# A routed scatter on one NeuronCore: the memset that GpSimd ran between chunks of indirect DMAs is taken out

### What does this kernel compute?

```python
# layer 0: depthwise conv, norm over channels, routing to 8 experts, residual
x = dwconv7x7(input) + dw_bias                     # input (32, 128, 56, 56); T = 32*56*56 tokens
xf = layernorm(x).reshape(T, C)                    # C = 128
topv, topi = top_k(xf @ Wg + bg, 2); wts = softmax(topv)
order = argsort(-wts[:, 0])                        # tokens by priority
cap = int(1.25 * T / 8)                            # slots of each expert
slot = where(pos < cap, expert * cap + pos, 8 * cap)
buf = zeros((8 * cap + 1, C)).at[slot].set(xf[order], each row twice)        # the scatter
h = gelu(einsum('ecd,edf->ecf', buf[:-1], W1) + b1); y = einsum('ecf,efd->ecd', h, W2) + b2
moe = (y_with_a_zero_row[slot] * gate).sum over the two choices              # the gather
x = input + xf_as_image + layer_scale * moe_as_image
# layer 1: attention along H and W, then a 3x3 convolution 128 -> 128, batch norm, silu
out = silu(bn(conv3x3(x * a_w * a_h)))
```

### Which lines change?

The constant, the buffer, the semaphore, the function and its one call go. GpSimd runs the index copy and the load of the next chunk right behind the last indirect DMA of a chunk. All else stays.

```diff
-LULL = 3000
...
         zero = sb("zero", [128, 1], U32)
-        lull, rested = sb("lull", [128, LULL]), sem("rested")
...
-            def rest(n):
-
-                if n > 0:
-                    pool.wait_ge(rested, n)
-                pool.memset(lull[:], 0.0).then_inc(rested, 1)
-
...
                     for j in range(CHK):
                         for c in range(2):
                             pool.indirect_dma_start(
                                 out=xe[:, :], out_offset=bass.IndirectOffsetOnAxis(ap=index[ch][:, c, j:j + 1], axis=0),
                                 in_=chunk[ch][:, j * C:(j + 1) * C], in_offset=None,
                                 bounds_check=DROP - 1, oob_is_err=False).then_inc(scattered[ch], 16)
-                    rest(n)
                     if ch == 0 and not first:
```

### What does the profiler show before the change?

One profiled execution on the slowest core, in us unless ns is written; L12 is line 12 of the kernel. 1 busy time (PEld: TensorE's weight loads), 2 busy tenths in 40 slices (PEclk: granted clock), 3 DMA queues, 4 the chain that ended last, 5 costly groups with the idle time before them and its releaser, 6 DMA issues. The chain is left out here.

```text
span 7414.6 us, 68952 instructions
## 1 busy us (share of the span) xinstructions
PE 5211.3 (70%) x20564; PEld 2836.6 (38%) x20564; DVE 2362.6 (32%) x4527; ACT 1454.0 (20%) x3608; POOL 3555.6 (48%) x3625
## 2 busy tenths in 40 slices
PE   9999991027777778777779932666666666666669
PEld 5656591014434334334345521333332333333234
DVE  0022279801111111111112223444443444444343
ACT  2233364002222222222223310000000000000001
POOL 0000000077887887887860057556554555545440
PEclk9999995558888888888889965788777877777779
DMA  8877698223333222222222232333344665645460
GB/s 172 183 191 195 170 269 288 74 82 98 98 91 94 81 74 82 76 76 77 77 60 67 67 116 72 90 91 91 89 86 80 90 92 86 89 81 87 79 61 31
DMA packets 840382, 770.16 MB, mean 104 GB/s; under 512 B 594480, under 2 KB 668172, under 8 KB 836050
## 3 DMA queue, kind: packets, MB, share of 16 engines
q1 hardware_dynamic: 666322, 466.30, 22.9%
q0 software_dynamic: 109312, 198.40, 17.1%
q10 hardware_dynamic: 64512, 102.79, 4.0%
HBM read 440.11 MB, written 385.75 MB: 111 GB/s over the span
## 5 line engine op out<-in xcount | busy, mean ns | idle before, releaser
L1108 PE MATMUL cp<-padded,taps_o 128*128 128x448 f32 x4032 | 1767.9, 589 | 557.2 <-issue 376.9
L1075 POOL DMA_INDIRECT y_ring<-ye,index_o x1568 | 1603.2, 1022 | 483.5 <-issue 483.5
L759 POOL DMA_INDIRECT xe<-chunk,index x1568 | 1539.4, 982 | 477.5 <-issue 474.1
L842 PE MATMUL hid_ps<-xt,w_sb 128*128 128x448 f32 x2240 | 1101.9, 644 | 478.1 <-DVE xt L907 476.4
L1108 PEld LDWEIGHTS cp<-padded,taps_o 128*128 128x128 f32 x4032 | 817.5, 206 | 1444.9 <-issue 1283.1
L888 ACT ACTIVATE hid<-hid_ps,b_cols 128x448 f32<-128x448 f32 x1120 | 704.6, 633 | 1970.8 <-PE hid_ps L842 1178.1
L850 PE MATMUL y_ps<-hid,w_sb 128*128 128x448 f32 x2240 | 906.4, 548 | 24.3 <-DVE yt L913 24.3
L842 PEld LDWEIGHTS hid_ps<-xt,w_sb 128*128 128x128 f32 x2240 | 486.1, 228 | 925.6 <-issue 691.3
L907 DVE COPY xt<-xt_ps 128x448 f32<-128x448 f32 x280 | 174.8, 624 | 1737.4 <-remote 955.6
L1172 ACT ACTIVATE outb<-cp,shift,s 128x448 f32<-128x448 f32 x224 | 162.1, 724 | 2658.3 <-remote 1446.2
L1252 DVE SCALAR_TENSOR_TENSOR summed<-tp,beta_o,summed 128x896 f32<-128x896 f32 x112 | 205.3, 1833 | 1460.4 <-remote 1098.5
(11 more groups left out here) (189 smaller groups left out, 3440.9 us busy)
## 6 DMA issues: line engine op xcount, KB each, us to landing
xe<-zeros SPq DMA_DIRECT2D x16, 3920.0 KB
rows_in<-xe SPq DMA_DIRECT2D x280, 224.0 KB
ye<-rows_out SPq DMA_DIRECT2D x280, 224.0 KB
xin<-in_x_dram SPq DMA_DIRECT2D x256, 196.0 KB
conv<-rows ACTq DMA_DIRECT2D x256, 196.0 KB
pix<-conv SPq DMA_DIRECT2D x224, 224.0 KB, 4.9
xn<-hat SPq DMA_DIRECT2D x112, 448.0 KB, 4.4
chunk<-xn POOLq DMA_DIRECT2D x112, 448.0 KB
```

Of the source, the lines that this page charges most:

```text
L759: pool.indirect_dma_start(out=xe[:, :], out_offset=bass.IndirectOffsetOnAxis(ap=index[ch][:, c, j:j + 1], axis=0), in_=chunk[ch][:, j * C: ...
L842: pe.matmul(hid_ps[f][:, 0:NT], w1_sb[e][:, f * 128:(f + 1) * 128], xt[e % 2][:], start=True, stop=True).then_inc(hid_done, 1)
L1075: pool.indirect_dma_start(out=y[ch][c][:, j * C:(j + 1) * C], out_offset=None, in_=ye[:, :], in_offset=bass.IndirectOffsetOnAxis(ap=index[ ...
L1108: last = pe.matmul(cp[i % 2][:, 0:HB * W], taps[:, t, :], padded[b][:, img, hb * HB + kh:hb * HB + kh + HB, kw:kw + W], start=(t == 0), st ...
```

### How long did it take before?

| What | Value |
|---|---|
| time, median of 3 | 7411.41 us |
| profiled execution: time, span | 7416.33 us, 7414.6 us |
| busy: PE, VectorE, ScalarE, GpSimd | 5211.3, 2362.6, 1454.0, 3555.6 us |
| scatter's indirect DMAs (L759) x1568: duration, first and last start | median 980 ns, 1478.8 to 3859.4 us |
| memset lull (L726) x112: duration, first and last start | median 2627 ns, 1496.5 to 3860.3 us |
| turning of the tiles (L833), first and last start | 1634.6 to 4307.6 us |
| xt copies from 1700 to 3860 us | 205 |
| VectorE's waits for xt (L907) in that stretch, ended by "remote" | 941.3 us, 100 times |

### Faster or slower?

Change in run time: +14.0%.

The kernel became slower: 8428.64 us median (8362.47 to 8478.12, 10 runs) beside 7397.19 us (7331.34 to 7446.42, 10 runs), a ratio of 1.140, 95% interval 1.1345 to 1.1458. The profiled execution's span is 8401.5 us, 986.9 us more than before. Some executions of a kernel are a few per cent slower as a whole; medians here take in all, ratios and intervals leave those out.

The account below looks back on a forecast made before the run. The expert tiles were taken to bound the kernel: about 97 by 3570 us, the other 183 at 6.84 us, ending at about 4820 us, 510 us later than before. Forecast 7920 us, between 7450 and 8400; slower by over 0.5% 0.82.

Parts of the forecast that it names:

- the tiles set the end: Expert phase: the tiles end at about 4310 us, GpSimd's scatter at 3860 us, and the output phase waits for the tiles.
- the delay builds up while indirect DMAs are issued and drains in the pause: Scatter: VectorE's delay grows during indirect DMAs and drains in the memset's pause; without one VectorE stood 35.4 us, ScalarE 48.7.
- one tile per 20 us: Tile rate during the scatter after the change: about 97 tiles by 3570 us, the other 183 at 6.84 us each.
- the scatter's end at 3570 us: GpSimd's stream loses 112 x 2.63 = 294 us of memsets, so the scatter ends at about 3570 instead of 3860 us.
- The strongest way to the other side: Index copy and load between chunks, under 1 us, drain the delay; two tiles a chunk, about 7170 us; chance of faster 0.14.
- the 18.7 of the prediction: Time in us of one scatter chunk on GpSimd without the memset, against 21.3 us with it.

### Why was the prediction right on the side and wrong in size?

**What made the kernel slower.** While GpSimd issued indirect DMAs without a break, the completions of TensorE's instructions reached VectorE and ScalarE only some 1.4 us apart, and a tile has 48 of them (24 matmuls, 24 weight loads). The memset of 2.63 us behind each chunk of 14 DMAs was time in which they came through. Without it 37 tiles instead of 180 (counted by VectorE's copy of the turned tile, xt) pass between 1750 and 3650 us; when the last scatter DMA starts, 41 of the 280 tiles have had their GELU instead of 214, and the other 239 follow at 6.84 us each: 3677 + 239 x 6.84 = 5312 us, and the last xt copy is at 5309 us. The output phase starts 1002 us later, and the span is 987 us longer. That it is the pause, and not the memset, is shown by two kernels without a memset: with GpSimd waiting for the landing of each chunk (1.26 us) the time was 7887 us, and with such a wait twice in a chunk it was 7312 us, against 7330 us of the kernel with the memset.

**Right: the tiles set the end, and the scatter doesn't.** The prediction read from the trace that the tiles end about 450 us after the scatter, and that a faster scatter is therefore worth nothing by itself. The kernel with two landing waits shows it the other way round: its scatter ends 128 us later than that of the kernel with the memset, and its tiles 175 us earlier.

**Right: the delay builds up while indirect DMAs are issued and drains in the pause.** The stalls of 35 and 49 us in the output phase, where two chunks of gather DMAs follow each other without a pause, showed it already in the kernel before. With the memset halved the kernel took 7890 us, between the two, so the delay is a matter of degree.

**Wrong: one tile per 20 us.** This was the term that failed, the price of a tile during a scatter without pauses. The prediction took a round figure, about twice the 10.6 us of before, gave no row for it, and counted 97 tiles by the end of the scatter. It was 51 us in the mean, 56 us in the median, and 41 tiles. At 6.84 us the 56 missing tiles are 383 us of the miss of 509 us, and the measured time of 8429 us lay above the predicted 7920 us and just above the range up to 8400 us. The stalls of 35 to 49 us were the better price, as they showed what a stream without a pause does; the 10.6 us were the mean of a chunk with one.

**Wrong, and smaller: the scatter's end at 3570 us.** It was 3677 us, another 107 us. GpSimd's own queue was held too: its register moves went from 29 to 691 ns, and a chunk took 19.7 us in the mean instead of the 18.7 of the prediction, which the median, 18.8, did meet.

**The strongest way to the other side did not come.** The index copy and the load between two chunks, under 1 us, did not let the delay drain. 1.26 us of waiting at the same place, on top of them, brought back half.

**Rivals that fell.** That VectorE and ScalarE are held for each of their own instructions: with three of the four parts of the second product left out, which changes TensorE's instructions alone (48 to 36 a tile), the median step from the copy xt to the scaling yt, between which that product lies, fell from 20.3 to 5.9 us; 1.4 us for each of the 4 instructions left would be 5.6 us. That the writing of the rows does it: with all rows dropped and the same DMAs issued, 39 tiles passed and the time was 8342 us. A rule in the Trainium skill, in SBUF — State Buffer, Who interferes with whom, would have given another cause: VectorE and GpSimd share a pair of ports, the pair goes to one of them for a whole instruction, and no other contention of engines is named there. Here ScalarE waited as well, 34 us for a hid_ps that TensorE had written; TensorE's semaphores were updated late and VectorE's at once; and SyncE's register operations in its loads took 700 instead of 46 ns. So the measurements speak for something else than that pair.

**What stays open.** Why TensorE's semaphores were updated late while GpSimd issued, and what path they share with it, was not seen. Nor is it known whether the issuing itself does it or the queue that it fills: that queue moved about as many packets when no row was written (5434 and 5319 in 200 us), and with nearly the same gap behind each chunk a wait for landing let 126 tiles through and a memset 104. The step goes by instructions, weight loads included, and every time here comes with records of the execution; no run tells whether the step is there when nothing is recorded. Nor is it known whether shorter DMAs, or fewer rows in each, would crowd it less. The output phase, whose code is the same in all these kernels, took 3001 to 3243 us in their traces; that is why the kernels with the 1.26 us wait and with the halved memset took the same time with experts that ended 128 us apart, and why the two landing waits, with tiles that ended 175 us earlier, took about the time of the memset. What makes it differ was not looked into.

### What carries over to other kernels?

A buffer that nobody reads may be filled for the sake of time: before taking out a pause on an engine that issues indirect DMAs, look at what the other engines do within it, and at a place of the same trace where no pause is. When waits of several engines end by no instruction that the profile shows, compare the moment at which the producer finished with that at which the consumer started, and count the producer's instructions between two such signals. A pause made of a wait for the landing of the DMAs can do the work of a filler (here twice in a chunk, 7312 us beside 7330 us), but it has to be long enough for the engines that are to get through: once in a chunk it left the kernel at 7887 us.

### What was unexpected of the hardware?

- Under GpSimd's unbroken issuing (980 ns a DMA and 0.3 us between two) signals from TensorE came in a step of 1.4 us per matmul or weight load: 5.6 us for 4, 11.2 us for 8, 22.3 us for 16.
- TensorE's semaphores were updated 34 and 54 us behind its work (hid_ps and xt_ps of one tile) and 0.12 us or less before the consumer started; VectorE's were updated 0.02 us after its copy, and TensorE took up its work 0.13 us after that copy.
- In the same time register operations of SyncE's loads took 700 ns and those of GpSimd 691 ns in the median, where 46 and 29 ns were usual; those of SyncE's stores (46 ns) and of ScalarE (35 ns) were as before.
- The effect came with indirect DMAs that wrote no row (8342 us), and with the DMA engines busy for 14 to 19% of the time.
- A wait for landing cost 1.26 us at the end of a chunk, and 2.46 us between two DMAs in its middle.
